# Gated delta attention: small levels as 32 x 32 products instead of 64 x 64

**Profile.** One profiled execution on the slowest core, in us unless ns is written; L12 is line 12 of the kernel. 1 busy time (PEld: TensorE's weight loads), 2 busy tenths in 40 slices (PEclk: granted clock), 3 DMA queues, 4 the chain that ended last, 5 costly groups with the idle time before them and its releaser, 6 DMA issues. The chain is left out here.

```text
span 531.0 us, 22546 instructions; the slowest of 8 cores (521.0 to 531.0 us)
## 1 busy us (share of the span) xinstructions
PE 467.6 (88%) x9298; PEld 359.3 (68%) x9298; DVE 407.1 (77%) x921; ACT 336.4 (63%) x701; POOL 324.2 (61%) x422
## 2 busy tenths in 40 slices
PE   1867688899999999999999999999999999999995
PEld 1556576676767676767676767677767676777674
DVE  5997776969898989798989897979797989754212
ACT  2455484667777777677777776767677776614120
POOL 2046584758686868586868685858586868461101
PEclk9978789979999999899999998989899999999996
DMA  8910001010101010101010101010101000000001
GB/s 243 314 41 2 1 1 36 9 36 6 40 7 38 9 37 9 37 9 37 9 38 7 38 9 38 8 37 8 38 5 41 3 8 9 2 4 6 2 2 41
DMA packets 6437, 16.83 MB, mean 32 GB/s; under 512 B 960, under 2 KB 3136, under 8 KB 5824
## 3 DMA queue, kind: packets, MB, share of 16 engines
q1 hardware_dynamic: 6336, 15.39, 9.1%
HBM read 14.86 MB, written 0.52 MB: 29 GB/s over the span
## 5 line engine op out<-in xcount | busy, mean ns | idle before, releaser
L1457 POOL TENSOR_TENSOR G<-G 128x256 f32<-128x256 f32 (+2 forms) x96 | 66.8, 695 | 73.0 <-PE bank L437 47.7
L1112 DVE SCALAR_TENSOR_TENSOR acc<-bank,smalls,acc 128x510 f32<-128x510 f32 x144 | 106.4, 739 | 4.7 <-ACT acc L802 3.4
L1148 DVE TENSOR_TENSOR KQ<-KQ,G 128x512 f32<-128x512 f32 (+1 forms) x112 | 83.9, 749 | 17.3 <-PE bank L446 11.1
L1465 POOL TENSOR_TENSOR KL<-KL,G 128x256 f32<-128x256 f32 x96 | 70.5, 734 | 4.7 <-PE bank L446 4.6
L870 ACT ACTIVATE M<-bank 128x256 f32<-128x256 f32 x80 | 30.3, 379 | 54.1 <-PE bank L468 47.4
L437 PE MATMUL bank<-KQ,KL 128*64 128x64 f32 x1280 | 55.3, 229 | 2.8 <-POOL KL L1465 1.7
L1475 POOL TENSOR_TENSOR osq<-osq,qsq 128x512 f32<-128x512 f32 x16 | 20.5, 1283 | 59.0 <-ACT osq L935 59.0
L1488 POOL TENSOR_TENSOR mb<-cst,b2n 128x128 f32<-128x128 f32 x96 | 42.8, 465 | 21.3 <-DVE b2n L1135 21.3
L437 PEld LDWEIGHTS bank<-KQ,KL 128*64 128x64 f32 x1280 | 44.4, 138 | 12.8 <-issue 10.2
L371 PE MATMUL bank<-xh,whi 128*128 128x512 f32 x96 | 48.0, 500 | 2.4 <-DVE acc L1112 1.4
L802 ACT ACTIVATE acc<-bank,smalls 128x512 f32<-128x512 f32 x48 | 33.0, 687 | 25.4 <-PE bank L373 25.0
(11 more groups left out here) (159 smaller groups left out, 1215.4 us busy)
## 6 DMA issues: line engine op xcount, KB each, us to landing
wraw<-wh_dram SPq DMA_DIRECT2D x16, 448.0 KB, 3.3
wo<-wo_dram SPq DMA_DIRECT2D x1, 2048.0 KB, 19.8
slots<-wup_dram SPq DMA_DIRECT2D x1, 1024.0 KB, 9.5
slots<-wgt_dram SPq DMA_DIRECT2D x1, 1024.0 KB, 12.8
slots<-wdn_dram SPq DMA_DIRECT2D x1, 1024.0 KB, 15.1
wgb<-wgb_dram SPq DMA_DIRECT2D x16, 64.0 KB, 1.8
xt<-x_dram SPq DMA_DIRECT2D x1, 512.0 KB, 3.7
out_dram<-xt SPq DMA_DIRECT2D x2, 256.0 KB, 2.0
```

The lines of the kernel that those rows point to most:

```text
L1112: STT(a, s, smalls[:, u.h, c0 + 3 - j:c0 + 4 - j], a, ALU.mult, ALU.add).then_inc(S[f"cv{j}_{n}"], 1)
L1148: TT2(o, o, g, ALU.mult).then_inc(S[f"kq{2 * h}"], 1)
L1457: GT(G[2 * h][:, :].unsqueeze(2), g2[:, :, 0, :], g2[:, :, 1, :], ALU.mult)
L1465: GT(o, s, g, ALU.mult).then_inc(S[f"kl{2 * h}"], 1)
```

**Timings so far.**

| what | value |
|---|---|
| median of 3 runs | 530.42 us (529.62 to 530.58) |
| the profiled execution's own time | 532.74 us |
| its span on the slowest core, core 4 | 531.0 us |
| spans of the cores | 521.0 to 531.0 us |
| granted TensorE clock, cores 4 and 5 | 0.953 (531.0 us) and 0.983 (521.0 us) |
| PE busy, matmul records | 467.6 us (88%), 9298 |
| DVE busy | 407.1 us (77%) |
| ACT busy | 336.4 us (63%) |
| POOL busy | 324.2 us (61%) |
| PE busy in L437, levels 2 to 32 | 55.3 us, 1280 records |
| PE busy in L437, level 1 | 11.0 us, 256 records |

**Task.**

```python
def step(S, inp):
    qt, kt, vt, gt, bt = inp
    S = S * gt[..., None]
    pred = jnp.einsum('bhk,bhkv->bhv', kt, S)
    delta = (vt - pred) * bt[..., None]
    S = S + kt[..., None] * delta[:, :, None, :]
    o = jnp.einsum('bhk,bhkv->bhv', qt, S)
    return (S, o)
_, o = jax.lax.scan(step, S0, (q, k, v, g, beta))     # S0 = 0, tokens in order
normed = o * jax.lax.rsqrt(jnp.mean(o * o, -1, keepdims=True) + EPS) * norm_w
o = normed * jax.nn.sigmoid(g2)
x = x + o @ Wo + ffn(xn)
```

**Patch.** At levels 1 to 16 each half chunk's product is split in two: 16 products of 32 weight columns and 32 moving columns (16 keys and 16 queries), each into its 32 rows and into the columns of the bank where the same results stood before. The quarter of each 64 x 64 result that joins tokens of different 32-token blocks is no longer computed; it was masked away before. Level 32 stays as it was. Since parts of a bank are now read without having been written in the first head, bank bB is cleared once at the start (bA is filled by an earlier product).

```diff
-                for c, t0, rows in chunk_halves():
-                    right = halves(KQ[:, :, t0:t0 + H], h)[:, :, :, 1, :]
-                    last = mm(bnk[rows, c * H:(c + 1) * H].rearrange("p (k n h) -> p k n h", k=2, h=h),
-                              left[:, t0:t0 + H], right, start=True, stop=True)
+                if h < SB:
+                    for c, rows, block in small_blocks():
+                        tokens = slice(c * P + rows.start, c * P + rows.stop)
+                        right = halves(KQ[:, :, tokens], h)[:, :, :, 1, :]
+                        pairs = slice(block.start // (2 * h), block.stop // (2 * h))
+                        last = mm(bnk[rows, c * H:(c + 1) * H].rearrange("p (k n h) -> p k n h", k=2, h=h)[:, :, pairs, :],
+                                  left[:, tokens], right, start=True, stop=True)
+                else:
+                    for c, t0, rows in chunk_halves():
+                        right = halves(KQ[:, :, t0:t0 + H], h)[:, :, :, 1, :]
+                        last = mm(bnk[rows, c * H:(c + 1) * H].rearrange("p (k n h) -> p k n h", k=2, h=h),
+                                  left[:, t0:t0 + H], right, start=True, stop=True)
                 last.then_inc(S[f"lv{h}_mm"], 1)
...
-            for t in (L[0], L[1]):
+            for t in (L[0], L[1], bB):
                 nc.vector.memset(t[:], 0.0)
```

**Predicted.** PE is busy over nine tenths of steady heads, but its fixed order and chains through other engines hide most of the saving: 530.4 - 1.3 (13 heads) - 1.2 (last head) + 0.2 (bank clearing) = 528.1 us, range 523.0 to 533.0.

**Outcome.** The kernel now needs 2.0% more time.

The changed kernel took 540.45 us (median of 4, 537.38 to 543.78) against 530.02 us before: ratio 1.0199, 95% interval 1.0137 to 1.0261. It is slower by 2.0% (by the interval 1.4% to 2.6%); the prediction was 528.1 us.

A forecast was written before the change was run, and what follows sets the result against it.

The forecast's parts named there:

- What a level saves: Levels 1 to 16: each falls from 0.69 to about 0.45 us, 19 us of PE time over 16 heads.
- The rival that four products reading the same 128 partitions could not stream together: Levels 1 to 16: a level stays at 0.69 us and the time at 530.6 us; chance of the same time 0.25.
- Little of it on the path: Steady heads: waits for R, osq, rr and M hide most of the saving; 0.1 us a head over 13 heads, 1.3 us.
- The instruction supply: PE may wait for instructions with 1280 more matmul records and as many weight loads; about 534 us, chance of slower 0.25.
- The clock: In the slower case, one more stretch at the lower granted clock on the slowest core; part of the about 534 us.

**Why the prediction was wrong.**

The main cause of the measured 10.4 us (530.02 to 540.45 us) is that TensorE ran out of instructions: with five levels as 16 products instead of 8, runs of small products used up its program faster than the next blocks of 256 instructions were ready. The gaps inside groups of equal small products grew from a mean of 0.88 us a core to 8.35 us, all at block edges; each ended 1.19 to 1.65 us after the landing of the next packet of TensorE's program, and the granted clock fell behind the longest on five cores. With the same narrow levels but 640 products taken out elsewhere, no such gap was left and the kernel took 527.35 us. How the 10.4 us divide between the gaps, the clock behind them and the second loss told below is not settled.

- **What a level saves (right).** The prediction put a level at about 0.45 us instead of 0.69. It took 0.46 us at full clock. The rival that four products reading the same 128 partitions could not stream together fell with that. "TensorEngine Tiling (Array Packing)" of the Trainium skill, in Tiling Modes, lists 128 x 32 as four tiles beside two of 128 x 64; the two lengths agree with it.
- **Little of it on the path (right in kind, a little small).** The prediction held that fixed chains through ScalarE, VectorE and GpSimd hide most of the saving, and counted 0.1 us a head. Heads without a gap, from one gate product to the next, took 25.4 to 25.9 us, against 25.8 to 25.9 us before: up to 0.4 us. At level 8 the saving came back as a wait: the inverse's second product starts 0.10 us after ScalarE has written M, as it did before, and PE is idle for 0.33 us ahead of it.
- **The instruction supply (the step that failed).** The sum held no term for 1280 more matmul records and as many weight loads; that PE might wait for instructions stood only as the way to the slower side, at about 534 us, with a single further stretch of low clock. The gaps cost 7.5 us more a core than before, directly.
- **The clock (missed with it).** A gap of 1.93 us brought the clock from 1.00 to 0.50, that is from 2.4 to 1.2 GHz. Around one such place, PE after the gap on core 5 and then on core 7 (stretch, its length, busy time and records, granted clock, DMA share, GB/s):

```profile
266.00:279.00 13.00, 13.00 (x139) 0.50 0.14 42
```

```profile
266.00:279.00 13.00, 11.54 (x222) 1.00 0.14 43
```

  In 13 us core 5 got through 139 records and core 7, which had the same gap and kept its clock, through 222. "TensorE: Matmul & The Clock Gate" of the Trainium skill, in What's actually happening, says that idleness throttles the array and activity releases it; on five cores the trace agrees, on core 4 with the fall at 264.9 us, 1.7 us into the gap, and three cores with such a gap stayed at 1.00. The head with the gap took 28.3 to 29.1 us on every core. The head behind it took 29.6 to 30.9 us on the five cores whose clock fell and 25.5 to 26.2 us on the three others: some 4 us more. Over the run the mean clock fell from 0.974 to 0.958, which at two levels means that about 17 us more of a core's span ran at 1.2 GHz (2 x 0.042 x 531 us against 2 x 0.026 x 525 us). Not all of it lies behind the gaps: from 125 to 515 us a core spent 6.4 us at the low clock before and 14.1 us after, but from 90 to 125 us, where the second loss lies, 1.3 us before and 11.1 us after.
- **Not the count alone.** The kernel before with the products of levels 1 to 16 split only along the moving columns has the same 10,578 records, and it had gaps of at most 0.8 us a core: its level takes 1.15 us, so the program is used more slowly. It was slow (547.35 us) by that length. With the change at levels 8 and 16 alone, which stand between groups of 32 small records, the kernel took 541.51 us; at levels 1 and 4 alone, with as many more instructions, 532.51 us.
- **The block edges.** With 64 instructions added at the start of TensorE's program, the gaps moved to other products and all 102 kept their remainder by 256.

A second loss is only partly explained. On six of the eight cores the first steady head took 29.2 to 29.6 us; on the other two 25.2 and 26.7 us. There VectorE's scaling of KQ met GpSimd's sum on gbuf at the same moment and took 1.71 to 1.82 us. The two lines on core 4, VectorE and then GpSimd:

```profile
99.24 1.82 DVE L1156 TENSOR_TENSOR KQ<-KQ,G 128x512 f32<-128x512 f32 x1
99.23 1.28 POOL L1478 TENSOR_TENSOR gbuf<-gbuf,grel 128x512 f32<-128x512 f32 x1
```

On the two other cores the same scaling took 0.68 and 0.85 us. On core 4 PE then waited 1.07 us for VectorE, and its clock halved; on the other five it waited 0.96 to 0.99 us, with the same fall. This is no lack of instructions. The narrow levels need not bring it: at that place no scaling of KQ took more than 0.79 us with the change at levels 8 and 16 alone, which took 541.51 us all the same, so a slowdown of this size does not hang on it. Whether it comes in each execution of the changed kernel, or only in the profiled one, was not tried.

**What to carry to other kernels.**

Before splitting a product into smaller ones, count the instructions that TensorE must take in per microsecond at that place, not only the array's time: three small groups in a row, 192 instructions in 1.46 us, ran dry often here, 160 in 1.46 to 1.70 us before only seldom, and 160 in 1.65 us, with the inverse's product widened, inside no group (from the first start to the last end of the groups). A gap inside a group of equal products, marked "issue" and found at the same product on every core, is a sign of instruction supply; dividing its position in the program by 256 and looking for the packet of the instruction queue that lands before its end show it. "Issue" ahead of a group's first product can be a plain wait for another engine. If a narrow form is wanted at one place, instructions can be given back beside it: narrow levels with a wide first product of the inverse and wide key norms made this kernel 0.7% faster than before.

**What the hardware showed that was not expected.**

- TensorE's program arrives while it runs, in packets of 16.4 KB, 256 instructions each (75 packets and 1.23 MB before, 85 and 1.39 MB after). PE never went on from a gap at a block edge sooner than 1.19 us after the landing of the packet. "Trainium Architecture — The Big Picture" of the Trainium skill, in The software stack, has the streams copied to the engines when the program is loaded, in instructions of 64 bytes. The size agrees, 16.4 KB by 256; the time does not, as the queue carried the packets during the execution, and the measurement decides.
- Halving the moving columns saved nothing: 32 records of 64 weight columns and 32 moving columns took 1.15 us, about 30 ns a record ((1.15 - 0.225) us / 31), as much as the records with 64 moving columns before ((0.69 - 0.229) us / 15 = 31 ns). With 32 weight columns it was 8 ns ((0.46 - 0.20) us / 31). In the first of these forms four records in a row go to the same half of the rows, before it was two; whether the weight columns or this order sets the pace was not separated.
